# Sorting only the edges with a true source, counting the rest by one-hot products, and moving nine chunks of experts beside the final sums

## The diff under test

Four things change. (1) After 28 stages on 8192 columns the network runs levels 7, 8 and 9 on 4096 columns, stores from each block the keys that may be used (336 of 1024) to memory, and goes on with 128 of 1024 keys: levels 8 to 17 on 1024 columns. Sixteen more counts decide whether that is allowed. (2) The search and the leaves cover 128 columns of group bounds where they covered 256. (3) The number of clamped edges of each node is counted from the stored keys: DVE compares the low and the high digit of 16 keys per lane with 0 to 127 (two one-hot tensors of 128 x 2048, bf16) and PE sums 16 products of 128 x 128 in PSUM, 168 such steps: 40 beside the leaves, 128 beside two chunks of experts. (4) The experts are spread anew: 10 chunks in the sort, 1 under the leaves, 2 with the one-hots, 6 in the edge chunks (now 6 unrolled), 4 under the gates, and 9 in `merge_experts`, whose loop is unrolled and whose PSUM tiles are single; the stores of the output go from ACT to POOL.

```diff
-COLS = GROUPS // P
+COLS = NODES // P
+REAL_KEPT, USED_KEPT, BLOCK = 128, 336, 1024
+REPEATS = EC // BLOCK * USED_KEPT
+PER_STEP = 16
...
+def repeat_digits(v, keys, tmp_low, tmp_high, low, high, then):
+
+    then(v.tensor_scalar(tmp_low, keys, SRC_BITS, P - 1, ALU.logical_shift_right, ALU.bitwise_and))
+    then(v.tensor_scalar(tmp_high, keys, SRC_BITS + PB, None, ALU.logical_shift_right))
+    then(v.tensor_copy(low, tmp_low))
+    then(v.tensor_scalar(high, tmp_high, float((OFF + NODES) // P), None, ALU.subtract))
+
+
+def one_hot(v, out, digits, values):
+
+    return v.tensor_tensor(out, digits[:, None, :].to_broadcast([P, P, PER_STEP]), values, ALU.is_equal)
...
-        whole, half_net = Network(LB, KEPT_LEVEL + 1, common), Network(LB - 1, KEPT_LEVEL, common)
+        RUN_LEVEL = BLOCK.bit_length() - 2
+        whole = Network(LB, KEPT_LEVEL + 1, common, 8)
+        few = Network(LB - 3, KEPT_LEVEL + 1, common + sum(range(KEPT_LEVEL, RUN_LEVEL + 1)), 4)
...
+                        step(v.memset(repeats[:, :], 0.0))
+                        cur, nxt = keep(cur, nxt, EC, run, run // 2)
                         for bit in reversed(range(KEPT_LEVEL - 1)):
-                            cur, nxt = stage(w, cur, nxt, bit, KEPT_LEVEL)
-                        first += 1
+                            cur, nxt = stage(EC // 2, cur, nxt, bit, KEPT_LEVEL)
+                        for level in range(KEPT_LEVEL + 1, RUN_LEVEL + 1):
+                            for bit in reversed(range(level)):
+                                cur, nxt = stage(EC // 2, cur, nxt, bit, level)
+                        step.settle()
+                        assert cur is net.start
+                        dve.sem_inc(repeats_ready, 1)
+                        cur, nxt = keep(cur, nxt, EC // 2, BLOCK // 2, REAL_KEPT)
+                        dve.wait_ge(repeats_stored, 32)
+                        for bit in reversed(range(KEPT_LEVEL)):
+                            cur, nxt = stage(w, cur, nxt, bit, KEPT_LEVEL + 1)
+                        first = net.first_level + 1
...
-UNDER_RUNS, UNDER_ROWS, IN_SORT, UNDER_LEAVES, BEFORE_EDGES = 5, 9, 17, 4, 26
-EARLY, IN_GATES = CHUNKS, 4
+UNDER_RUNS, UNDER_ROWS, IN_SORT, UNDER_LEAVES, BEFORE_EDGES = 5, 7, 10, 1, 13
+FIXED_CHUNKS, IN_CHAIN = 6, 4
+IN_GATES, LATE = 4, 9
+EARLY = CHUNKS - LATE
+assert BEFORE_EDGES + FIXED_CHUNKS + IN_GATES == EARLY
+HOTS = REPEATS // PER_STEP
+HOTS_UNDER_LEAVES = 40
 GATE_UNITS = {"weights": (2, 12), "rstd": (3, 4), "softmax": (3, 13)}
-STEPS_AT = [4, 2, 14, 2, 14, 4, 14, 5, 14, 6, 14, 7, 14, 8, 14]
+STEPS_AT = [14, 0, 4, 0, 4, 1, 4, 1, 4, 1, 4, 2, 4, 2, 6]
...
+                def hots(first, last):
+
+                    for b in range(first, last):
+                        if b >= 2:
+                            dve.wait_ge(hot_used, b - 1)
+                        cols = slice(b * PER_STEP, (b + 1) * PER_STEP)
+                        one_hot(v, low_hot[b % 2][:, :, :], repeat_low[:, cols], values[:, :, :]).then_inc(hot_made, 1)
+                        one_hot(v, high_hot[b % 2][:, :, :], repeat_high[:, cols], values[:, :, :]).then_inc(hot_made, 1)
...
+                hots(HOTS_UNDER_LEAVES, HOTS)
+                dve.wait_ge(hot_used, HOTS)
+                do(v.tensor_tensor(count1[:, :], ps_repeats[:, 0:NT], repeats[:, :], ALU.add))
...
+                    for b in range(first, last):
+                        pe.wait_ge(hot_made, 2 * b + 2)
+                        for c in range(PER_STEP):
+                            mm = nc.tensor.matmul(ps_repeats[:, 0:NT], low_hot[b % 2][:, :, c], high_hot[b % 2][:, :, c],
+                                                  start=(b == 0 and c == 0), stop=(b == HOTS - 1 and c == PER_STEP - 1))
+                        mm.then_inc(hot_used, 1)
+
+                def experts_and_hots(chunks, first, last):
+
+                    steps, n = len(chunks) * (UNITS + LAG), last - first
+                    for at in range(steps):
+                        early.products(pe, chunks[at // (UNITS + LAG)], at % (UNITS + LAG))
+                        hots(first + n * at // steps, first + n * (at + 1) // steps)
...
-                    for name in ("peaks", "peak_lanes", "sums", "sum_lanes"):
-                        step(name)
-                    if isinstance(n, int):
-                        for k in range(UNITS + LAG):
-                            early.products(pe, BEFORE_EDGES + n, k)
...
+                    step("peaks")
+                    step("peak_lanes")
+                    experts(0, IN_CHAIN)
+                    step("sums")
+                    step("sum_lanes")
+                    experts(IN_CHAIN, UNITS + LAG)
...
+                m = 0
+                for late, merges in order:
+                    n = len(merges)
+                    for i, c in enumerate(merges):
+                        if late < LATE:
+                            for s in range(steps * i // n, steps * (i + 1) // n):
+                                early.products(pe, EARLY + late, s)
+                        k, j = m % Y_RING, m // Y_RING
+                        pe.wait_ge(y_loaded[k], j * 48 + 48)
+                        for e in range(EXPERTS):
+                            if m:
+                                pe.wait_ge(y_gated, (m - 1) * EXPERTS + e + 1)
+                            nc.tensor.matmul(spread[e][:, :], pick[:, e, :], gate[k][:, :], start=True, stop=True).then_inc(spread_made, 1)
+                        m += 1
```

More of the change, by code:

```diff
@@ L59, in wait_alone, with sort_edges @@
         engine.sem_inc(passed, 1)
-def sort_edges(nc, edge_src, edge_dst, keys_dram, src_dram, dst_dram, placed_dram, counts, leaf, bound, early, w):
+def repeat_digits(v, keys, tmp_low, tmp_high, low, high, then):
[5 more added lines that the diff above has]
+    return v.tensor_tensor(out, digits[:, None, :].to_broadcast([P, P, PER_STEP]), values, ALU.is_equal)
+def sort_edges(nc, edge_src, edge_dst, keys_dram, src_dram, dst_dram, placed_dram, repeats_dram, counts, leaf, bound, repeats, early, w):
     with ExitStack() as ctx:
@@ L142, in either @@
             with eng.Else():
-                run(half_net)
+                run(few)
         with nc.Block() as block:
@@ L265, in _ @@
                     step.settle()
+                for k, limit in enumerate((NODES, GROUPS)):
+                    step.settle()
+                    for b in range(EC // BLOCK):
+                        at = k * (EC // BLOCK) + b
+                        step(v.tensor_scalar(z[:, b * BLOCK:(b + 1) * BLOCK], cur[:, b * BLOCK:(b + 1) * BLOCK], float_of((limit + OFF) << SRC_BITS), 0.0,
+                                             ALU.is_lt, ALU.add, accum_out=in_block[:, at:at + 1]))
+                step.settle()
+                for k, kept in enumerate((REAL_KEPT, USED_KEPT)):
+                    cols = slice(k * (EC // BLOCK), (k + 1) * (EC // BLOCK))
+                    step(v.tensor_scalar(z[:, cols], in_block[:, cols], float(kept), 0.0, ALU.is_gt, ALU.add, accum_out=below[:, 2 + k:3 + k]))
+                    step.settle()
+                step(v.tensor_tensor(below[:, 0:2], below[:, 0:2], below[:, 2:4], ALU.add))
+                step.settle()
                 step(v.tensor_tensor(below[:, 0:1], below[:, 0:1], below[:, 1:2], ALU.add))
@@ L278, in rest, with keep @@
                     cur, nxt = start
[L279 to L283, removed]
+                    def keep(cur, nxt, width, run, kept):
+                        a = cur[:, 0:width].rearrange("p (h d l) -> p h d l", d=2, l=run)
+                        a = a[:, :, 0, 0:kept], a[:, :, 1, run - kept:run]
+                        w = width // run * kept
+                        o = nxt[:, 0:w].rearrange("p (h t l) -> p h t l", t=2, l=kept)
                         for d in range(2):
@@ L389, in run @@
                 def run(net):
+                    if net is whole:
+                        steps = (EC - REPEATS) // PER_STEP
+                        for b in range(steps):
+                            pe.wait_ge(hot_made, 2 * b + 2)
+                            for c in range(PER_STEP):
+                                last = nc.tensor.matmul(ps[1][:, 0:P], by_value(1)[:, :, c], by_value(2)[:, :, c],
+                                                        start=(b == 0 and c == 0), stop=(b == steps - 1 and c == PER_STEP - 1))
+                            last.then_inc(hot_used, 1)
                     for n, (src, _) in enumerate(net.sides):
@@ L1132, in gelus, with attention @@
             act.dma_start(self.y_dram[c:c + 1, :, e * CT * T:(e + 1) * CT * T].rearrange("o p (c t) -> (o p) c t", c=CT), self.y[e][:, :, :]).then_inc(self.y_stored[e], 16)
-def attention(nc, keys_dram, src_dram, dst_dram, leaf, bound, tables, w, seg_dram, gates_dram, counts, early, placed_dram):
+def attention(nc, keys_dram, src_dram, dst_dram, leaf, bound, repeats, tables, w, seg_dram, gates_dram, counts, early, placed_dram, repeats_dram):
```

(100 more changed lines are left out.)

180 lines of the change are left out of this document (123 added, 57 removed).

## The computation

```python
edge_index = jax.random.randint(ks[6], (2, N_EDGES), 0, B * N, jnp.int32)   # B * N = 65536

h = (x_flat @ W_gat).reshape(M, HEADS, NUM_EXPERTS)                          # M = 16384
src = jnp.concatenate([edge_index[0], loops]); dst = jnp.concatenate([edge_index[1], loops])
a_src = (h * att_src).sum(-1); a_dst = (h * att_dst).sum(-1)
e = leaky_relu(a_src[src] + a_dst[dst], negative_slope=0.2)
ee = jnp.exp(e - segment_max(e, dst, num_segments=M)[dst])
alpha = ee / (segment_sum(ee, dst, num_segments=M)[dst] + 1e-16)
agg = segment_sum(h[src] * alpha[:, :, None], dst, num_segments=M)
scores = _layernorm(agg + b_gat, ln_gamma, ln_beta).reshape(M, HEADS, NUM_EXPERTS).mean(1)
w, topk_i = softmax(top_k(scores, 2)) ...
for ei in range(NUM_EXPERTS):
    g = jnp.where(topk_i == ei, w, 0.0).sum(-1)
    hh = gelu(x @ W1[ei] + b1[ei])                    # 256 -> 512
    out = out + g[..., None] * (hh @ W2[ei] + b2[ei]) # 512 -> 256
```

## The kernel as it stood

| what | value |
|---|---|
| device time, median of 3 runs | 7196.43 us (7196.33 to 7200.46) |
| the profiled execution's own time, and its span | 7196.41 us, 7194.7 us |
| PE busy | 5531.9 us (77%) |
| DVE busy | 5257.6 us (73%) |
| ACT busy | 3227.0 us (45%) |
| POOL busy | 4335.6 us (60%) |
| mean granted clock of PE, as a share of full speed | 0.799 |

### Its profile

The page is one execution under the profiler, slowest core; times in us unless marked ns, Lnnn a source line. Parts: engine busy times, 40 slices in busy tenths (PEclk is TensorE's granted clock), DMA queues, the critical chain, the costliest instruction groups (busy, mean ns, idle before and its releaser), DMA issues. The chain is left out here.

```text
span 7194.7 us, 59894 instructions
## 1 busy us (share of the span) xinstructions
PE 5531.9 (77%) x14664; PEld 2123.5 (30%) x14664; DVE 5257.6 (73%) x5561; ACT 3227.0 (45%) x5182; POOL 4335.6 (60%) x1811
## 2 busy tenths in 40 slices
PE   6887888888888888888877698878879497102976
PEld 2222222222222222222222243334464143001422
DVE  5888888888888888888889799988862102222389
ACT  5666666666666666676766222222202122000300
POOL 5888888888888888888888100000017677776300
PEclk8888878787878787888887898988959798556955
DMA  3444444444344444444444410100023122112177
GB/s 90 96 102 95 109 94 107 97 99 101 95 102 97 106 97 104 98 102 94 103 94 97 196 48 37 39 32 32 31 56 99 54 57 49 28 19 35 47 274 294
DMA packets 288865, 648.91 MB, mean 90 GB/s; under 512 B 125106, under 2 KB 138930, under 8 KB 281810
## 3 DMA queue, kind: packets, MB, share of 16 engines
q1 hardware_dynamic: 231378, 532.13, 29.0%
q10 hardware_dynamic: 24192, 90.19, 3.1%
q0 software_dynamic: 33024, 23.93, 2.1%
HBM read 226.57 MB, written 150.99 MB: 52 GB/s over the span
## 5 line engine op out<-in xcount | busy, mean ns | idle before, releaser
L762 DVE TENSOR_TENSOR_SCAN hb<-da,carry,hb 128x512 f32<-128x512 f32 x2048 | 2474.6, 1264 | 320.9 <-ACT da L1013 309.2
L674 POOL TENSOR_TENSOR hb<-delta_du_by_state,b_by_state 128x2048 f32<-128x2048 f32 x512 | 2309.7, 4531 | 187.1 <-PE psy L888 111.5
L1013 ACT ACTIVATE da<-delta_du_by_state,a_by_state 128x512 f32<-128x512 f32 x2048 | 1376.8, 684 | 623.8 <-DVE hb L762 603.3
L679 POOL TENSOR_TENSOR hb<-hb,c_by_state 128x2048 f32<-128x2048 f32 x224 | 1011.2, 4514 | 472.1 <-ACT carry L1027 472.1
L888 PE MATMUL psy<-hb,fold 128*32 128x512 f32 x4096 | 699.6, 762 | 626.1 <-DVE hb L745 547.8
L1105 PE MATMUL e_up<-e_xn,w 128*128 128x512 f32 x2048 | 978.1, 603 | 90.1 <-DMA e_xn<-x_normed 87.6
L1114 PE MATMUL e_down<-e_hid,w 128*128 128x512 f32 x2048 | 962.9, 595 | 15.6 <-ACT e_hid L1123 15.6
L1123 ACT ACTIVATE e_hid<-e_up,b 128x512 f32<-128x512 f32 x512 | 351.4, 687 | 1343.5 <-PE e_up L1105 1343.3
L1199 POOL MEMSET g_ones<- 128x128 f32 x1 | 0.2, 204 | 1354.1 <-POOLq L145 1354.1
L745 DVE TENSOR_TENSOR hb<-hb,c_spread 128x2048 f32<-128x2048 f32 x288 | 651.4, 2262 | 24.2 <-PE c_spread L870 23.8
L1230 POOL DMA_INDIRECT src_rows<-node_src,s_idx x512 | 519.7, 1015 | 156.0 <-issue 156.0
(11 more groups left out here) (307 smaller groups left out, 6782.7 us busy)
## 6 DMA issues: line engine op xcount, KB each, us to landing
delta_du_by_state<-delta_du SPq DMA_DIRECT2D x2048, 128.0 KB, 2.4
early_expert_outputs<-e_y ACTq DMA_DIRECT2D x128, 512.0 KB, 2.6
y_in<-early_expert_outputs SPq DMA_DIRECT2D x32, 2048.0 KB
b_by_state<-b_c_rows SPq DMA_DIRECT2D x128, 256.0 KB, 5.3
x_in<-in_x SPq DMA_DIRECT2D x32, 512.0 KB, 3.4
c_by_state<-b_c_rows SPq DMA_DIRECT2D x128, 128.0 KB, 5.8
x<-in_x SPq DMA_DIRECT2D x32, 512.0 KB, 3.5
x_after_mamba<-x SPq DMA_DIRECT2D x32, 512.0 KB, 2.8
```

What stands on the lines that cost most here:

```text
L674: g.tensor_tensor(hb[s % 4][:, :, :], rep[d % 2][:, :, 1, :], bt[par][:, gr:gr + 1, :].to_broadcast([P, QB, T]), ALU.mult).then_inc(dbu_ma ...
L679: g.tensor_tensor(hb[s % 4][:, :, :], hb[s % 4][:, :, :], ct[par][:, gr // 2:gr // 2 + 1, :].to_broadcast([P, QB, T]), ALU.mult).then_inc( ...
L762: v.tensor_tensor_scan(hb[s % 4][:, q, :], da[DA_OF[e]][:, :], hb[s % 4][:, q, :], carry[:, QB * d + q, gr:gr + 1], ALU.mult, ALU.add).the ...
L1013: f(da[DA_OF[e]][:, :], rep[d % 2][:, q, 0, :], ACT.Exp, scale=a_rep[:, QB * d + q, gr:gr + 1]).then_inc(da_made, 1)
```

## Expected

Bounds by stage: DVE in the sort, PE at half clock in the search, POOL in leaves and edge chunks, merge from DVE to PE. 7196 - 720 + 75 + 420 = 6971, forecast 6970 us, between 6850 and 7140.

## Measured

Change in run time: +1.1%.

The changed kernel took 7271.03 us (median of 4 runs, 7267.5 to 7301.74) against 7196.38 us (7195.64 to 7200.46): a ratio of 1.0114, 95% interval 1.0093 to 1.0135. It is 75 us slower, where 226 us less was forecast.

The account below looks back on a forecast made before the run.

Parts of the forecast that it names:

- two new PE stages: One-hot stretch and merge: 128 remaining one-hot steps with experts make 350 us on PE; the merge becomes PE-bound at 745 us.
- The step that failed: One-hot stretch: 2048 PE products at about 0.11 us plus two chunks of experts, 61 us each, make 350 us.
- Halving the gathers: Leaves: half the leaf gathers, at 1.25 us each with issue, saves 160 us.
- The strongest rival: One-hots: comparisons at fp32 pace, 2.29 us each, DVE needs 590 us, kernel ends near 7280 us; chance of slower 0.10.
- near the half of 2.29 that was forecast: One-hots: a bf16 comparison on DVE takes half of an fp32 one's 2.29 us, so 2.3 us a step.
- Up to the search, the sort above all: Sort: 890 us of stages and transposes fall to 380 us, 510 saved.
- The search: Search over group bounds: half of it saves 50 us.
- The merge: Merge: turns from DVE-bound, 326 us, to PE-bound, 745 us, 420 more.
- all but PE's busy time: Merge: 40 us of ends on top of the experts and spreading on PE.
- the spreading products: Merge: 256 products on PE at full clock, about 0.6 us each, make 155 us.
- The edge chunks stayed with POOL: Edge chunks: stay POOL-bound near 80 us each, where PE had idled, so their experts are free.
- up to the first edge chunk: Node bounds to first edge chunk: node placing and two chunks of gathers on POOL hide all but some 60 to 90 us.

## Review

### Why the prediction was wrong

The prediction set the time that the shorter sort saves against two new PE stages and came to 6970 us. Measured was 7271 us, 75 us slower than before.

**The main cause.** The one-hot products, which count the clamped edges, ran at 241 ns each, and PE was busy for 654.65 of the 655 us of their stretch. They are slow because their moving operand is read with a step of 32 bytes. With that operand read from neighbouring elements and all else as in the change (such a kernel adds up other products than the counts need, so it shows the price of the step and is no remedy), a product took 67 ns and the kernel 6947 us (one run); with both operands so, 61 ns and 6976 us, 0.9705 of the kernel before (0.9688 to 0.9721). With only the weights so it stayed at 7266 us. The change as a whole saved 528 us in the sort and 61 in the search, and paid 366 in the merge and 410 between the node bounds and the first edge chunk; the last term is the one that makes it a loss.

**The step that failed: "on PE 2048 products at about 0.11 us with two chunks of experts (61 us each) make 350 us".** They made 655 us: in this stretch the rows of the products have 490 us, where the sum has 225, and the rows of the two chunks 183, where it has 122 (the rows overlap by 18 us). The prediction gives no row for the 0.11 us and takes no notice of how the operands are addressed; with the moving operand from neighbouring elements a product took 0.067 us at the full clock and 0.121 us at half of it, so without the step the 0.11 us would have been about right or too much. The 241 ns is not in the rows read from the kernel before, as no product in them reads a moving operand with such a step. The reading was open in the diff: the operand is `high_hot[b % 2][:, :, c]`, the last of its dimensions is the one that is picked, and 16 elements of bf16 lie between two reads. By the Trainium skill, page "Advanced Engine Details and Errata", section "Memory Cachelines", SBUF has lines of 16 bytes, and an access that needs another line each time pays a penalty. By that page the step of 32 bytes costs and neighbouring elements do not: the runs agree (241 and 67 ns). It also says that two hits on a line are needed to absorb the latency of the access; at 8 bytes, two elements to a line, the runs show 126 ns, where a third of the penalty is left (59 of 174 ns), so there the measurement decides.

**The same error in the leaves.** In this stage POOL fetches the 128-key leaves of the sorted keys. Halving the gathers was to save 160 us and saved 63: the stage took 266 us. The 40 one-hot steps beside it, 640 products at 241 ns, are 154 us of PE beside a chunk of experts at a clock of 0.70, and PE was busy 246 of 267 us. With both operands from neighbouring elements the stage took 207 us (4771.9 to 4979.3). That leaves some 40 us of the miss, and POOL accounts for them: its 128 gathers were busy for 159 us in this stage, where 128 of 0.944 us, the time of one before, would be 121. That DVE's comparisons lengthen them is argued below from the overlap, and was not isolated.

**The strongest rival had the time and not the cause.** It gave 7280 us if DVE's comparisons, which make the one-hots, ran at the 2.29 us of fp32. They ran at 1.22 us, near the half of 2.29 that was forecast; DVE stood idle 352.7 us in the one-hot stretch waiting for the products. The Trainium skill, page "VectorE: DVE Perf Modes", section "What auto-detection actually checks", gives two 16-bit elements at a time if every tensor is 16-bit with a step of one; the trace agrees, 2048 elements in 1225 ns against 2292 for as many fp32. The layout in which DVE ran at this pace, 16 columns side by side, is the one that gives PE its step: the operand is laid out for its writer, at the cost of its reader. What the comparisons would cost if they wrote the other layout was not run.

**TensorE's clock was the smaller part.** It stood at 0.67 in the one-hot stretch, and the experts' matmuls in it paid for that: the first matmuls of the experts (`e_up`) took 1049 ns in the mean there, where they took 604 in the kernel before, and the rows of the two chunks have 183 us, where they have 127 with both operands contiguous, at a clock of 0.98. But the one-hot products ran at one pace, 21 in 4.5 us, at 2.4 GHz and at 1.2 GHz. With neighbouring elements the stretch ran at 0.95 and 0.98, although PE was then busy for only about three quarters of it (266.02 of 345 us with the moving operand alone contiguous). What lowers the clock under the strided products was not isolated.

**What was right.** Up to the search, the sort above all: -528 us, forecast -510. The search: -61, forecast -50. The merge: 691 us where 745 was forecast; it changed hands from DVE (299 of 325 us) to PE (666 of 691) as said, and the miss is that all but PE's busy time came to 25 us, where 40 was forecast, and the spreading products, which overlap, to 124.6 us of PE, where 155 was forecast. The edge chunks stayed with POOL; they took 52 us less from first to last, as POOL had gathered two of them (128 gathers, the last begun at 5432.4 us) while the one-hots ran on to 5705 us.

**A term that was missing and partly hid the gain.** Most of POOL's indirect DMAs that started under one of DVE's comparisons took about 1.96 us in place of 0.98. In the changed kernel DVE mostly waits, and the 128 that place the nodes keep their median of 983 ns. Once the products are fast it matters: with only one of each 16 products left, the one-hots were done at 5296.6 us, but the first edge chunk began at 5349.5, and the kernel took 6969 us. With all 16 at 61 ns it took 6976 us, so a still faster product would bring nothing here. That the kernel with both operands contiguous lands near the 6970 us of the forecast is therefore partly chance: 51 us less in the merge (694 us) and some 30 less in the sort and the search stand against some 40 us more each in the leaves (207 us, forecast 169) and up to the first edge chunk (378 us, forecast 337).

### What to carry to other kernels

Before pricing a matmul by its shape, read the step of its moving operand in bytes: with 16 or 32 bytes from one element to the next a bf16 product of 128 columns took 236 to 241 ns, where neighbouring elements took 61 to 67 at the full clock and 121 at half of it. The stationary operand cost next to nothing when strided (67 ns against 61), so if a tile must be strided for one side, try the weights first. And when an engine's work is moved, list what runs beside it in the new place: POOL's indirect DMAs took up to twice as long under DVE's comparisons, and they were next in line for the critical path.

### What the runs showed of the hardware that was not expected

The step of the moving operand and the pace of a 128 x 128 bf16 product with 128 moving columns: 2 bytes 67 ns, 8 bytes 126 ns, 16 bytes 236 ns, 32 bytes 241 ns, all with weights 32 bytes apart; 2 bytes with weights also contiguous 61 ns; 32 bytes with contiguous weights 235 ns. The pace at 32 bytes is the same at 2.4 and at 1.2 GHz; at 2 bytes it is 67 ns at the first and 121 ns at the second.

An indirect DMA of POOL that starts 0.1 us after the start of one of DVE's comparisons (two bf16 inputs in SBUF, 1.22 us) takes 1.96 us in place of 0.98. In the kernel with one of each 16 products left, all 20 placements that started outside a comparison took 0.98 us, and 103 of the 108 that started under one took 1.7 us or more. A timeline of the kernel with the moving operand contiguous shows a pair of them, one under the comparisons and one in a pause of DVE:

```profile
5161.73 1.22 DVE L75 TENSOR_TENSOR low_hot<-repeat_low,values 128x2048 bf16<-128x2048 bf16 x1
5161.84 1.97 POOL L1326 DMA_INDIRECT a_dst_at_starts<-node_a_dst,g_start_idx  x1 [0.30 <-issue]
...
5162.86 1.22 DVE L75 TENSOR_TENSOR high_hot<-repeat_high,values 128x2048 bf16<-128x2048 bf16 x1
...
5165.40 0.98 POOL L1326 DMA_INDIRECT a_dst_at_starts<-node_a_dst,g_start_idx  x1 [0.30 <-issue]
```

One that starts late in a comparison loses little, as here in the changed kernel:

```profile
5162.30 1.23 DVE L75 TENSOR_TENSOR low_hot<-repeat_low,values 128x2048 bf16<-128x2048 bf16 x1 [1.46 <-PE ps_repeats L1529]
...
5163.29 1.09 POOL L1326 DMA_INDIRECT a_dst_at_starts<-node_a_dst,g_start_idx  x1 [0.30 <-issue]
```

Both the slow one and this one end 2.08 us after the comparison began, some 0.85 us after it ended, as if the indirect DMA had been held until then. The few that start within 0.03 us of the comparison's start mostly keep their 0.98 us.

The Trainium skill, page "SBUF — State Buffer", section "Who interferes with whom", says that a DVE instruction with two inputs in SBUF contends with a GpSimd instruction that reads SBUF; the trace agrees as far as such overlaps can show it. In the kernel before, the same 128 placements ran beside an almost idle DVE (0.24 of 167 us) at a median of 982 ns and a longest of 1014. No run took the comparisons alone away from the changed kernel, so the cause is argued from these overlaps, and from the two medians (983 ns with DVE busy for 302 of 655 us, 1965 ns with DVE at 45 of 50), and not isolated.
